# Quantised 3x3 convolution as 64x32 tiles over row parities, and the next convolution read from its unnormalised input

**Profile.** How to read it: one execution, slowest core, us unless ns; L and a number is a source line. 1 busy time by engine, 2 the same in 40 slices (tenths; PEclk the granted TensorE clock), 3 DMA queues, 4 the chain that set the end, 5 groups by cost and what they waited for, 6 DMA issues and landing times.

```text
span 411.2 us, 16194 instructions
## 1 busy us (share of the span) xinstructions
PE 257.0 (63%) x7528; PEld 151.7 (37%) x7528; DVE 250.0 (61%) x379; ACT 218.5 (53%) x185; POOL 215.9 (53%) x238
## 2 busy tenths in 40 slices
PE   0000100434578798789669977997897999619910
PEld 0000100423335464455336543554554654304500
DVE  1829899334975574786634663747757765502574
ACT  1089992204043734863861385259458648805464
POOL 0199866082394351994866396559835630630000
PEclk9999999997859699999957987998999999956975
DMA  8999400046061160262882179233622212050027
GB/s 269 400 429 419 187 1 0 0 145 277 3 207 55 51 220 5 53 237 115 279 271 109 41 250 287 111 133 89 256 96 75 108 66 90 2 215 11 5 102 306
DMA packets 17651, 61.39 MB, mean 149 GB/s; under 512 B 3376, under 2 KB 12944, under 8 KB 13456
## 3 DMA queue, kind: packets, MB, share of 16 engines
q1 hardware_dynamic: 17584, 60.36, 40.3%
HBM read 38.34 MB, written 16.78 MB: 134 GB/s over the span
## 4 chain that ended last, share of the span: by engine, by line
PE 46%; DVE 17%; issue 10%; POOL 10%; DMA 8%; ACT 7%; SPq 1%; DVEq 0%; POOLq 0%; ACTq 0%
PE ring L979 44%; DVE amax L759 7%; DMA xs<-xb_dram 4%; ACT xs L442 3%; DVE bn_c L832 2%; DMA hpad<-w_dram 2%; POOL xs L648 2%; DVE xs L847 2%; PE ring L917 2%; POOL apad L597 2%; DVE xs L817 1%; DVE bn_c L739 1%; DVE bn_x L824 1%; ACT hpad L460 1%; ACT apad L451 1%
## 5 line engine op out<-in xcount | busy, mean ns | idle before, releaser
L832 DVE BATCH_NORM_STATS2 bn_c<-ring 128x6 f32<-128x512 f32 x128 | 79.6, 684 | 64.6 <-PE ring L979 64.6
L979 PE MATMUL ring<-hpad,w12t 32*32 32x512 f32 x2560 | 99.6, 622 | 13.0 <-DMA hpad<-hpad 11.5
L979 PE MATMUL ring<-apad,w12t 32*32 32x512 f32 x2560 | 99.2, 651 | 9.9 <-issue 5.2
L979 PEld LDWEIGHTS ring<-apad,w12t 32*32 32x32 f32 x2560 | 54.6, 108 | 48.6 <-issue 33.4
L979 PE MATMUL ring<-qpad,w0t 32*32 32x512 f16 x2016 | 45.8, 452 | 32.6 <-issue 11.3
L979 PEld LDWEIGHTS ring<-hpad,w12t 32*32 32x32 f32 x2560 | 49.0, 105 | 44.9 <-issue 30.1
L440 ACT COPY hpad<-ring 128x1024 f32<-128x1024 f32 x32 | 32.2, 1014 | 57.2 <-DVE bn_c L832 57.2
L648 POOL TENSOR_TENSOR xs<-xs 128x1024 f32<-128x1024 f32 x24 | 56.2, 2367 | 2.7 <-ACT xs L468 2.7
L442 ACT COPY xs<-ring 128x1024 f32<-128x1024 f32 x32 | 32.1, 1005 | 37.0 <-DVE bn_c L832 37.0
L817 DVE SCALAR_TENSOR_TENSOR xs<-ring,single,xs 128x1024 f32<-128x1024 f32 x32 | 39.7, 1278 | 18.3 <-PE ring L979 13.1
L451 ACT ACTIVATE apad<-xs,params 128x1536 f32<-128x1536 f32 (+1 forms) x24 | 36.6, 1534 | 17.4 <-POOL params L577 17.4
(11 more groups left out here) (87 smaller groups left out, 230.1 us busy)
## 6 DMA issues: line engine op xcount, KB each, us to landing
xs<-xa_dram SPq DMA_DIRECT2D x9, 2048.0 KB, 9.8
xs<-xb_dram SPq DMA_DIRECT2D x8, 2048.0 KB, 9.2
out_dram<-xs SPq DMA_DIRECT2D x14, 1024.0 KB, 4.2
apad<-apad SPq DMA_DIRECT2D x16, 192.0 KB, 2.8
hpad<-xa_dram SPq DMA_DIRECT2D x1, 2048.0 KB, 8.7
out_dram<-xs SPq DMA_DIRECT2D x4, 512.0 KB, 2.9
apad<-apad SPq DMA_DIRECT2D x16, 48.0 KB, 3.1
hpad<-hpad SPq DMA_DIRECT2D x16, 48.0 KB, 7.4
```

Source lines behind the costliest of these rows:

```text
L832: ins = nc.vector.bn_stats(bn[f"c{v}"][:, QUADS * g + k, :], ring[:, QUADS * g + k, :])
L979: ins = nc.tensor.matmul(ring[C * c:C * (c + 1), QUADS * g + r, :].rearrange("p (y x) -> p y x", x=IMG), w, window(v, b, r, c, g, dy, dx), ...
```

**Starting point.**

| what | before |
|---|---|
| time, median of 2 runs (lowest to highest) | 410.63 us (409.93 to 411.33) |
| time of the profiled execution | 413.08 us |
| its span | 411.2 us |
| TensorE busy | 257.0 us (63%) |
| VectorE, ScalarE, GpSimd busy | 250.0, 218.5, 215.9 us |
| share of the 16 DMA engines, queue q1 | 40.3% |
| mean granted clock of TensorE (of 2.4 GHz) | 0.901 |
| DMA packets, of these under 2 KB | 17651, 12944 |

**Reference program.**

```python
def _quantize_per_tensor(t):
    s = jnp.max(jnp.abs(t))
    q = jnp.clip(jnp.round(t * (MAXV / s)), -MAXV, MAXV)
    return (q, s)

def _L0_conv_ref(x, weight, bias):                       # 3x3, 32 -> 32 channels
    qx, sx = _quantize_per_tensor(x)
    qw, sw = _quantize_per_tensor(weight)
    out = lax.conv_general_dilated(qx, qw, window_strides=(1, 1), padding=((1, 1), (1, 1)),
                                   dimension_numbers=('NCHW', 'OIHW', 'NCHW'))
    out = out * (sx * sw / (MAXV * MAXV))
    return out + bias.reshape(1, -1, 1, 1)

def _disco_conv(x, w):                                   # w (32, 32, 36), five taps of a 3x3 differ from 0
    kern = jnp.einsum('oik,khw->oihw', w, PSI)
    return jax.lax.conv_general_dilated(x, kern, window_strides=(1, 1), padding='SAME',
                                        dimension_numbers=('NCHW', 'OIHW', 'NCHW'))

def _instnorm_lrelu(x):
    mu = jnp.mean(x, axis=(2, 3), keepdims=True)
    var = jnp.var(x, axis=(2, 3), keepdims=True)
    xn = (x - mu) * jax.lax.rsqrt(var + EPS)
    return jnp.where(xn >= 0, xn, SLOPE * xn)

def _L1_conv_ref(image, weight1, weight2):
    h = _instnorm_lrelu(_disco_conv(image, weight1))
    return _instnorm_lrelu(_disco_conv(h, weight2))

x = x + _L0_conv_ref(_gn(x), L0_conv_weight, L0_conv_bias)
x = x + _L1_conv_ref(_gn(x), L1_conv_weight1, L1_conv_weight2)
```

**Patch.**

- Convolution 0: the partitions hold (half of the image, row parity, channel) in place of four bands. A matmul contracts 64 partitions, two parities of 32 channels, so nine taps become six passes: three that use both parities ("near") and three whose other 32 weight rows are zero. An image takes 192 matmuls of 64x32 in place of 288 of 32x32. PSUM is handed over by row parity.
- Convolution 1 reads x1 itself. GpSimd multiplies its weights by the image's group scale (`scale_taps`), VectorE writes the group's mean into the frame round x1 (`frame`). The shift drops out in the instance norm that follows. `make_a` on ScalarE and `apad` are gone.
- x1 lies in padded tiles, five at a time. Its load and the store of the result go as four DMAs per image, with rows of 512 bytes on the padded side; images 0 and 1 are loaded while the maximum is still being taken. The bias is added by ScalarE for all images.
- The group sums are written to DRAM and read back in place of the gathering matmul, but for three of them.
- The order of the DMA queue is changed, also at the end: `h_edges(B - 2)` stands before the stores of image 5.

Lines that are the same in kind, renamings and the rest of the orders are left out of this diff.

```diff
+LIVE = 5
+TAPS_0 = 12
...
+GATHERS = {(0, 1, 0): (6, "x1", 0), (2, B - 2, 0): (4, "c1", B - 1)}
+BY_PE = {("x1", 0), ("c1", B - 1), ("c2", B - 1)}
 GATHER_COL = {"x": 0, "x1": 0, "c1": 64, "c2": 128}
+GATHER_SET = {"x1": 1, "c1": 1, "c2": 0}
...
-        apad = [sb(f"apad{p}", [P, QUADS, CHUNK + 2, PITCH], F32) for p in range(2)]
+        live = [sb(f"live{n}", [P, QUADS, CHUNK + 2, PITCH], F32) for n in range(2)]
         hpad = [sb(f"hpad{p}", [P, BAND + 2, PITCH], F32) for p in range(2)]
+        c2one = sb("c2one", [P, COLS], F32)
...
         def x_again(b):
-            return slot(b - 6) if b >= 6 else slot(b)
+            return slot(5) if b == B - 1 else slot(b)
+        PADDED = QUADS * (CHUNK + 2) * PITCH
         def x1_of(b):
-            return slot(b - 6) if b >= 6 else slot(b)
+            n = b % LIVE
+            return live[n] if n < 2 else xs[:, (n - 2) * PADDED:(n - 1) * PADDED].rearrange(
+                "p (q r c) -> p q r c", q=QUADS, c=PITCH)
...
             def q_edges(b):
                 if b < 2:
-                    sp.wait_ge(q_dve, 4 * b + 2)
+                    sp.wait_ge(q_dve, 4 * b + 4)
                     sp.wait_ge(q_border, b + 1)
                 else:
                     sp.wait_ge(q_pool, 4 * (b - 1))
-                band_halo(q_of(b), q_halo[b % 2])
+                tile, signal = q_of(b), q_halo[b % 2]
+                sp.dma_start(tile[3 * C:P, 0, 1:1 + IMG], tile[C:2 * C, BAND, 1:1 + IMG]).then_inc(signal, 16)
+                sp.dma_start(tile[0:C, BAND + 1, 1:1 + IMG], tile[2 * C:3 * C, 1, 1:1 + IMG]).then_inc(signal, 16)
...
-            def a_edges(b):
-                sp.wait_ge(a_ready, 3 * b + 1)
-                tile, signal, e = apad[b % 2], a_halo[b % 2], QUADS - 1
+                tile, signal = hpad[t % 2], h_halo[t % 2]
+                sp.dma_start(tile[C:P, 0, 1:1 + IMG], tile[0:P - C, BAND, 1:1 + IMG]).then_inc(signal, 16)
+                sp.dma_start(tile[0:P - C, BAND + 1, 1:1 + IMG], tile[C:P, 1, 1:1 + IMG]).then_inc(signal, 16)
+            def x1_edges(b):
+                sp.wait_ge(taken[0], 4 * (b + 1))
+                tile, signal, e = x1_of(b), x1_halo[b % 2], QUADS - 1
...
             def load_xb(b):
                 if b == 0:
+                    sp.wait_ge(max_done, 6)
+                elif b == 1:
+                    sp.wait_ge(max_done, 7)
+                elif b == 2:
                     sp.wait_ge(low_act, 2)
-                sp.wait_ge(low_pool, low_pool_count(b, 4) if b else 2)
-                sp.dma_start(x1_of(b), xb_d[b, :, :]).then_inc(xb_in[b], 16)
-            def load_again(b):
-                sp.wait_ge(stored_of[b - 6], 32)
-                sp.dma_start(x_again(b), xa_d[b, :, :]).then_inc(x_in_again[b], 16)
-            def store(t, parts=2):
-                for n in range(parts):
-                    if t < 6:
-                        sp.wait_ge(out_pool, QUADS * t + (n + 1) * QUADS // parts)
-                    else:
-                        sp.wait_ge(out_dve, QUADS * (t - 6) + (n + 1) * QUADS // parts)
-                    cols = COLS // parts
-                    sp.dma_start(out_d[t, :, n * cols:(n + 1) * cols],
-                                 x1_of(t)[:, n * cols:(n + 1) * cols]
-                                 ).then_inc(stored_of[t] if t < 3 else stored, 16)
+                    sp.wait_ge(low_pool, low_pool_count(1, 4))
+                elif b < LIVE:
+                    sp.wait_ge(q_pool, 4 * (b - 2))
+                if b >= LIVE:
+                    sp.wait_ge(stored_of[b - LIVE], 16 * QUADS)
+                for n in BIAS_ORDER:
+                    sp.dma_start(inner(x1_of(b))[:, n], grid(xb_d[b, :, n * PIECE:(n + 1) * PIECE])
+                                 ).then_inc(xb_in[b], 16)
+            def write_share(s, b):
+                sp.wait_ge(stat_step[s], b + 1)
+                if s == "x1":
+                    to = stat_d[s].rearrange("k f q e -> q k f e")
+                else:
+                    to = stat_d[s].rearrange("k q e -> q k e")
+                sp.dma_start(to, own_stat[s][:, 1:3]).then_inc(written[s], 16)
+            def read_share(s, b):
+                sp.wait_ge(written[s], 16 * shares(s, b))
+                if s == "x1":
+                    of = stat_d[s].rearrange("k f q e -> k (f q) e")
+                    for f in range(2):
+                        sp.dma_start(share[s][f:P:2, :, 1:3], of.unsqueeze(0).to_broadcast(
+                            [QUADS, C // 2, GN_MEMBERS, 2])).then_inc(shared[s], 16)
+                else:
+                    sp.dma_start(share[s][:, :, 1:3], stat_d[s].unsqueeze(0).to_broadcast(
+                        [QUADS, C, IN_MEMBERS, 2])).then_inc(shared[s], 16)
+            def store(t, n):
+                if t < 6:
+                    sp.wait_ge(out_pool, QUADS * t + n + 1)
+                else:
+                    sp.wait_ge(out_dve, QUADS * (t - 6) + n + 1)
+                sp.dma_start(grid(out_d[t, :, n * PIECE:(n + 1) * PIECE]), inner(x1_of(t))[:, n]
+                             ).then_inc(stored_of[t], 16)
+            load_xb(0)
+            load_xb(1)
             q_edges(0)
-            load_xb(0)
             q_edges(1)
-            load_xb(1)
-            a_edges(0)
+            x1_edges(0)
             load_xb(2)
             q_edges(2)
-            a_edges(1)
+            x1_edges(1)
+            write_share("x1", 1)
+            read_share("x1", 1)
+            write_share("c1", 0)
+            read_share("c1", 0)
             for t in range(B - 2):
                 if t + 3 < B:
                     load_xb(t + 3)
+                if t == 3:
+                    sp.wait_ge(q_pool, 4 * (5 - 1))
+                    sp.dma_start(x_again(B - 1), xa_d[B - 1, :, :]).then_inc(x_in_again, 16)
                 h_edges(t)
+                if t >= 1:
+                    write_share("c2", t - 1)
+                    read_share("c2", t - 1)
+                x1_edges(t + 2)
                 if t + 3 < B:
                     q_edges(t + 3)
                 if t >= 1:
-                    store(t - 1)
-                if t in (1, 2):
-                    load_again(t + 5)
-                a_edges(t + 2)
-            store(B - 3)
+                    store(t - 1, 0)
+                write_share("x1", t + 2)
+                if t >= 1:
+                    store(t - 1, 1)
+                read_share("x1", t + 2)
+                write_share("c1", t + 1)
+                read_share("c1", t + 1)
+                if t >= 1:
+                    store(t - 1, 2)
+                    store(t - 1, 3)
+            write_share("c2", B - 3)
+            read_share("c2", B - 3)
             h_edges(B - 2)
+            for n in range(QUADS):
+                store(B - 3, n)
             h_edges(B - 1)
-            store(B - 2)
-            store(B - 1, 4)
-            for t in range(3):
-                sp.wait_ge(stored_of[t], 32)
-            sp.wait_ge(stored, 16 * (2 * (B - 4) + 4))
+            write_share("c2", B - 2)
+            read_share("c2", B - 2)
+            for t in (B - 2, B - 1):
+                for n in range(QUADS):
+                    store(t, n)
+            for t in range(B):
...
-            def make_a(b, n):
-                if n == 0:
-                    act.wait_ge(norm_ready["x1"], b + 1)
-                    if b < 2:
-                        act.wait_ge(a_border, b + 1)
-                    else:
-                        act.wait_ge(conv_done[1], 2 * (b - 2) + 2)
-                nc.scalar.activation(chunks(apad[b % 2])[:, :, ROW_SETS[n], :], rows4(x1_of(b))[:, :, ROW_SETS[n], :],
-                                     ACT.Identity, bias=param(shift["x1"], b), scale=param(scale["x1"], b)
-                                     ).then_inc(a_ready, 1)
+                    to = c2_of(t).rearrange("p (r y c) -> p r y c", r=QUADS, c=IMG)[:, n::2, HALF * g:HALF * (g + 1), :]
+                nc.scalar.copy(to, pair_of(g, n)).then_inc(taken[v], 1)
+            def add_bias(b):
+                act.wait_ge(xb_in[b], 16 * QUADS)
+                for n in BIAS_ORDER:
+                    x = inner(x1_of(b))[:, n]
+                    nc.scalar.activation(x, x, ACT.Identity, bias=bias[:]).then_inc(biased, 1)
...
+            def scale_taps(b):
+                scale_of("x1", b, GN_EPS)
+                if b == 0:
+                    pool.wait_ge(w12_spread, 16 * (QUADS - 1))
+                if b >= 2:
+                    pool.wait_ge(conv_done[1], 2 * (b - 1))
+                nc.gpsimd.tensor_scalar(w1s[b % 2][:], w12t[:, 0], param(scale["x1"], b), 1.0, ALU.mult, ALU.mult
+                                        ).then_inc(w1_ready, 1)
...
             def group_moments(s, b):
-                dve.wait_ge(gathered[s], b + 1)
+                if (s, b) in BY_PE:
+                    dve.wait_ge(gathered[s], b + 1 - shares(s, b))
+                    of = gather_out(s, gather_bank(s))
+                else:
```

(185 more changed lines are left out.)

296 lines of the change are left out of this document (139 added, 157 removed).

**After the run.** Slower: a run takes 6.7% more time than it did.

The changed kernel takes 439.0 us (median of 11 runs, 436.11 to 444.33) against 410.8 us before (10 runs, 409.35 to 412.98). The ratio is 1.0668, with a 95% interval of 1.0635 to 1.07: it is slower by 6.7%. The profiled execution took 436.54 us, with a span of 434.7 us and a mean granted clock of 0.884 (before 413.08, 411.2 and 0.901).

A forecast was written before the change was run, and what follows sets the result against it. The prediction took TensorE to bound the steady state, which stays about as it is, with the gain at the start and end: 411 - 12 - 7, about 392 us, range 374 to 410.

The forecast's parts named there:

- stay about as it is: Steady state: convolution 0 costs some 4 us more in all, set against a 7.6 us wait for ScalarE's copies, which shortens.
- the ways to a slower kernel: 512-byte rows, queued sums over DRAM, VectorE holding PSUM: 5 us in each of six rounds, about 425 us; slower had 0.16.
- the other engines have slack: Steady state: nearly every long piece of the chain of waits is a TensorE matmul group, so TensorE bounds the kernel.
- 8.7 on the bad side: Convolution 0, per image: the price by columns alone, used with 5 us a round for the slower case of about 425 us.
- 4/3 by columns: Convolution 0: half as many tiles at a time, six passes taking the columns of twelve old ones, 8.7 us per image.
- 2/3 by instructions: Convolution 0: a third fewer instructions, so 4.4 us per image by instructions alone.
- The gains forecast there: Start: early loads and scaled weights in place of normalising into a second tile, 12 us; end: new queue order, 7 us.

**Why the prediction was wrong.**

**The main cause.** The kernel became slower because the sums that the normalisations need across partitions (group sums) now go to DRAM and back. With these sums gathered by a small matmul on TensorE again, and the 64x32 tiles, the second convolution from x1 (the unnormalised result of convolution 0), the padded rows and the early loads all kept, the kernel took 377.08 us, against 439.0 as changed and 410.8 before. The sums over DRAM cost about 62 us; everything else in the change saves about 34 us. (With the matmul VectorE also took the moments of convolution 2 one step earlier in a round. With only the sums of x1 on TensorE, and VectorE's order as in the changed kernel, the time was 402.96 us.)

**How it costs.** Before, a matmul between the taps gathered a sum, in two instructions of some 0.3 us. Over DRAM a sum needs a write, a semaphore and a read, 8 to 12 us in the chain of waits of the changed kernel (3.45 + 4.76 at 340.46, 7.47 + 4.33 at 259.40). SP, which issues all DMAs in order, stood 69.4 us in 20 waits for such writes, with edge rows, stores and the next sum behind it. VectorE, which takes the moments in program order, stood 103.9 us in 19 waits for the reads. A round of three convolutions grew from 35.0 us before to 40.4, and is 31.3 us with the matmul back. Of these 9.1 us a round, 45.6 in five, TensorE stands 36.9 us longer (46.7 in place of 9.8), and is busy 8.6 us longer, at a lower granted clock.

**By which way it reaches TensorE** is shown only in part. In one round the statistics that free PSUM, the matmuls' accumulator, stood behind VectorE's wait for the x1 sum, then ScalarE's copies behind them, then TensorE. But with those statistics put ahead of the wait in every round the kernel still took 432.54 us, 6.5 of the 62. VectorE's waits for the sums still came to 43.4 + 42.5 = 85.9 us there, the second figure for the other sums, up from 33.0. The larger part of the cost stays with the trips that stand in line in one queue and with the waits for them that are left. How much is the trip itself, how much its place among edge rows and stores, and how much VectorE's other waits, was not separated.

**The step that failed.** The prediction had the steady state "stay about as it is" and gave the sums over DRAM no term in its sum, only a place among the ways to a slower kernel, at 5 us in each of six rounds. They cost 40.4 - 31.3 = 9.1 us in each of the five rounds that were measured, and another 162.95 - 148.34 = 14.6 us before these. The reason that it gave was that TensorE bounds the kernel and "the other engines have slack". VectorE's busy time did stay the same (250.0 and 250.2 us), but it and SP work in order, and their slack did not cover waits that stand ahead of work others need.

**The way to a slower kernel.** The prediction did name the mechanism, VectorE waiting for sums in the same ordered queue and so holding PSUM. Its price does not come out of its own terms: 392 + 6 x 5 + 8 x (8.7 - 7) is about 436 us, not 425. That 436 lies near the 439.0 measured is luck, as the sums cost more than it says and the tiles nothing. What was missing in the mechanism is that the trips hold each other up. A write and read of the x1 sum put earlier in the queue cut the wait for that sum from 70.9 to 47.1 us, raised the wait for the others from 33.0 to 58.2, and left the time at 440.46 us.

**Tiles.** Convolution 0 was priced at 7 us an image in place of 6.5, and 8.7 on the bad side. With the sums on TensorE its matmuls are busy for 40.6 + 8.1 = 48.7 us, 6.1 us an image; before it was 52.2 us. Most of that gain is the clock and not the tiles. In rounds at a granted clock of 1.00 an image takes 5.40 to 5.79 us as 192 matmuls of 64x32, and took 5.51 and 5.78 us as 288 of 32x32 in the two rounds of the kernel before that had this clock. So neither 4/3 by columns nor 2/3 by instructions was right; the two forms cost about the same here. In the changed kernel the same 192 matmuls show 7.10 to 8.11 us an image, in rounds at 0.85 to 0.92, so the busy time of a group that is held up is not the price of its tiles.

**The steady state without the sums.** A round fell from 35.0 to 31.3 us, some 18.5 us in five, but not evenly. Four of the five rounds of the kernel before (columns: us, busy us of each engine with instructions, granted clock of TensorE, DMA share, GB/s):

```profile
157.96:190.13 32.17, 28.35 (x950) 16.85 (x960) 23.38 (x37) 21.04 (x18) 22.64 (x22) 1.00 0.36 121
190.13:230.83 40.70, 33.59 (x950) 18.95 (x962) 22.00 (x37) 21.10 (x19) 24.98 (x23) 0.83 0.51 173
230.83:268.50 37.67, 31.41 (x950) 17.64 (x961) 21.85 (x38) 21.10 (x19) 25.00 (x23) 0.91 0.56 188
...
301.55:332.90 31.35, 27.85 (x950) 17.32 (x960) 21.83 (x38) 20.87 (x19) 16.30 (x15) 1.00 0.26 90
```

The two at full clock took 32.17 and 31.35 us, and 31.12 and 30.12 with the change and the matmul; there "about as it is" held to some 1 us a round. The other 16.2 us come from the three between them, at clocks of 0.83 to 0.95 before, and of 1.00 with the change and the matmul. What disturbed these three before was not looked into.

**The start and the end.** The gains forecast there did come, and were outweighed by the sums. With the sums on TensorE VectorE takes the moments of x1 of image 2 at 148.34 in place of 157.96, 9.6 us earlier, where 12 were expected. From the moments of image 7 to the end it is 66.9 us in place of 78.3, 11.4 us, where 7 were expected: the edge rows no longer stand behind the stores, and TensorE's wait of 11.5 us for them is gone from its list. How much each part of the change gave there was not tested alone.

**Clock.** The mean granted clock fell from 0.901 to 0.884, and is 0.943 with the sums on TensorE. It goes with the stalls: 160 matmuls of convolution 2 that came right behind a wait of 7.41 us took 7.26 us at 0.74 in the changed kernel, and 5.54 us at 1.00, with no such wait ahead, in the kernel with the sums on TensorE.

**What to carry to other kernels.**

A small sum over DRAM is priced by its whole chain, write, semaphore and read, and by all that stands behind it in the queue and on the engine that waits, not by its bytes. Before a quick step in an ordered pipeline is replaced by a slow one, list what each in-order engine does next: the slack of its busy share does not cover a wait that stands ahead of work others need, and putting one such wait later can gain little while others stay (6.5 of 62 us here). When moving an entry in a queue cuts one wait, add up all the waits of that queue before calling it a gain. Compare two forms of a matmul in stretches of the same granted clock.

**What the runs showed of the hardware.**

- Writes of 1 KB took 3.45 to 7.47 us and reads of 4 KB 3.5 to 4.8 us in the chain of the changed kernel; the slowest write was issued at 259.40, behind a load and a reload of 2 MB each and two edge rows. The sums moved in packets of some 8 bytes (17,220 packets, 0.14 MB).
- Rows of 512 bytes did not make the kernel slow: 79,232 packets in place of 17,584 in queue q1, 51.6% of the DMA engines in place of 40.3%, and still the kernel with the sums on TensorE is the fastest of all, at 377.08 us.
- 192 f16 matmuls of 64x32 and 288 of 32x32, for the same image, took about the same time at a granted clock of 1.00: 5.40 to 5.79 us and 5.51 to 5.78 us.
- The granted clock was 1.00 in each of the five rounds of the kernel with the sums on TensorE, where TensorE stood 31.3 - 29.3 = 2.0 us a round. In the rounds of the changed kernel, where it stood 40.4 - 31.1 = 9.3 us, it was 0.85 to 0.92, so part of each round was at the lower of its two levels, 1.2 in place of 2.4 GHz.
